# The dense part of a group's feed-forward moved into the next group's stage

### What does this kernel compute?

```python
# graph network, 4 steps
xc = x_ctx * mask
pl = lin(x_loc, w_pl); pc = lin(xc, w_pc)
xj = concat([x_loc, xc, pl * pc])
q, k, v = lin(xj, w_q), lin(xj, w_k) * lin(cmd, w_pk), lin(xj, w_v) * lin(cmd, w_pv)
prob = softmax(leaky(edge scores by type from q, k, adj))
x_ctx = lin(concat([xc, prob @ v]), w_mu)
y = lin(concat([x_loc, x_ctx]), w_cb)
# block on y
o = causal attention with 16 heads of 8
h = y + rmsnorm(o @ wo)
dense = h + rmsnorm((silu(h @ w1) * (h @ w3)) @ w2)          # 512 wide
sparse = rmsnorm(sum over the best 2 of 8 experts of gate * expert(y))   # each 128 wide
out = x + dense + sparse
```

### Which lines change?

The dense chunks 8 to 11 with their squares (`sq_f`) and the last norm (`last`) become a third kind of point, "d", that stage n runs for group n - 2. One more stage at the end holds them for the last group. The points of all kinds have a new order. In the new table the dense chunks lie beside graph step 0 and the loads of q and k, ahead of the first `scores`. Buffers that the dense part shares with the attention of the next group (PSUM banks 4 to 7, `pa`, `pat`) bring new waits, and the split halves of `h` get a buffer of their own, for which two others are made smaller.

```diff
 ORDER = """                      (new table, beginning and end; old one in the section above)
+pc.0    | vr.0
+pr.0    | lg.0 va.0 turn_y.0
+tt.0    | q_sb.0
+z0.0    |
+ax.0    | g1.8 k_sb.0
+vs.0    | choose.0 g1.9 g2.8 g2.9
+ap.0    | th.8
+n0.0    |
+z1.0    | g1.10 g2.10
+n1.0    | q.0
+pens.0  |
+s0.0    |
+e0.0    | k.0 th.9 g1.11
+mc.0    | th.10 h1.8 g2.11
+vx.0    |
+ue.0    |
+e1.0    |
+vp.0    |
+pt0.0   | th.11 h3.8
+mc.1    | h1.9
+s1.0    |
+pt1.0   | sq_f.0 exps.0 h3.9 exps.1 pat.0
+u.0     | h3.10 h1.10 exps.2 h1.11 pat.1 down.8
+xc.0    | down.9
+p0.0    | exps.3 h3.11 down.10
+p1.0    | pat.2 max.0
+mu.0    | max.1 down.11
+msg.0   | scores.0 exps.4
+pr.1    | scores.1
+vx.1    | turn.0 scores.2
+vp.1    | scores.3 turn.1 last.0 max.2 pat.3
...
+mu.3    | down.6
+p0.3    | down.7
+ue.3    | res.0
+xl.0    |
+msg.3   |
+xc.3    |
+cx.0    |
+cb.0    | norm_m.0
+yt.0    |

+def late(what, index):
+    return what in ("sq_f", "last") or what in ("h1", "h3", "th", "g1", "g2", "down") and index >= E
-def points(cond, ffn):
+def points(cond, ffn, tail):
...
+            if stage == "f" and late(what, int(index)):
+                stage = "d"
+            if {"c": cond, "f": ffn, "d": tail}[stage]:

-NCB = P + 512 + TY * P + 512
-VP = 32 + HD
+NCB = P + 512
+VP = 32
-        hth = qk_h[:, 0, :]
-        htl = qk_h[:, 1, :]
+        hts = sb("hts", [P, 2, W], F32R)
+        hth, htl = hts[:, 0, :], hts[:, 1, :]

             def tile_free(f, tile):
+                if tile in TAIL_TILES:
+                    i = TAIL_TILES.index(tile)
+                    if i >= 3:
+                        what, c = TAIL_TILES[i - 3]
+                        pe.wait_ge(S["g1_sb" if what == "h1" else "g2_sb"], at(f, NC, c))
+                    elif f < NG - 1 and i < 2:
+                        pe.wait_ge(S["lg_sb"], at(f + 1, 1, 0))
+                        pe.wait_ge(S["va_sb"], at(f + 1, GB, GB - 1))
+                    elif f < NG - 1:
+                        pe.wait_ge(S["qk_lo"], at(f + 1, 2, 1))
...
                 if c == E:
                     pe.wait_ge(S["mo_sb"], at(f, GB, GB - 1))
+                    if f < NG - 1:
+                        pe.wait_ge(S["qk_lo"], at(f + 1, 2, 0))
...
                 elif what == "q":
-                        pe.wait_ge(S["fo_sb"], at(f - 1, 1, 0))
+                        pe.wait_ge(S["mo_sb"], at(f - 1, GB, GB - 1))
                 elif what == "scores":
+                        if not first:
+                            pe.wait_ge(S[("g1_sb", "g2_sb")[u]], at(f - 1, NC, NC - 1))
                 elif what == "values":
+                    if u == 0 and not first:
+                        pe.wait_ge(S["fo_sb"], at(f - 1, 1, 0))
                 elif what == "turn":
+                    elif not first:
+                        pe.wait_ge(S["g2_sb"], at(f - 1, NC, NC - 2))
...
-    body(0, True, False, True)
-    body(1, True, True, True)
+    body(0, True, False, False, True)
+    body(1, True, True, False, True)
     for n in range(2, NG - 1):
-        body(n, True, True, True)
-    body(NG - 1, True, True, False)
-    body(NG, False, True, False)
+        body(n, True, True, True, True)
+    body(NG - 1, True, True, True, False)
+    body(NG, False, True, True, False)
+    body(NG + 1, False, False, True, False)
```

More of the change, by code:

```diff
@@ L68 @@
 ORDER = """
[L69 to L80, removed]
+pc.0    | vr.0
[9 more added lines that the diff above has]
+pens.0  |
 s0.0    |
-n0.0    |
+e0.0    | k.0 th.9 g1.11
+mc.0    | th.10 h1.8 g2.11
+vx.0    |
+ue.0    |
@@ L83 @@
 e1.0    |
-vx.0    | va.0
-pt0.0   |
 vp.0    |
-ue.0    |
+pt0.0   | th.11 h3.8
+mc.1    | h1.9
 s1.0    |
[L89 to L120, removed]
-pt1.1   |
-msg.1   | max.12 turn.10 scores.13 exps.11
-pc.2    | pat.10 turn.11 exps.12 pat.11
@@ L124 @@
[L124 to L141, removed]
-n1.2    |
-u.2     | th.2
-pt0.2   |
-p0.2    |
@@ L146 @@
[L146 to L158, removed]
-pens.3  |
[L160 to L169, removed]
+pt1.0   | sq_f.0 exps.0 h3.9 exps.1 pat.0
[6 more added lines that the diff above has]
+pr.1    | scores.1
+pc.1    |
+vx.1    | turn.0 scores.2
+vp.1    | scores.3 turn.1 last.0 max.2 pat.3
+ax.1    |
+ap.1    | values.0
+pens.1  | exps.5 scores.4 pat.4 turn.2 exps.6 values.1 scores.5 turn.3
@@ new lines @@
+vs.1    |
+s0.1    | scores.6 turn.4
+e0.1    | values.2 max.3 values.3
+tt.1    | scores.7 max.4 pat.5 max.5 max.6
+z0.1    | max.7 exps.7
+ue.1    |
+z1.1    | inv.0 turn.5
+s1.1    | scores.8
+u.1     | max.8
+e1.1    | values.4 turn.6 scores.9 pat.6
+mu.1    |
+n0.1    | values.5
+n1.1    | exps.8 gw.0 turn.7 values.6 scores.10 max.9
+p0.1    | pat.7 turn.8 values.7 max.10 exps.9 pat.8 exps.10 scores.11 pat.9 turn.9 inv.1
+pt0.1   | values.8
+pt1.1   |
+p1.1    | max.11 scores.12 exps.11 pat.10
@@ new lines @@
+mc.2    | turn.10 values.9
+msg.1   | scores.13 max.12
+xc.1    | turn.11 values.10 exps.12 pat.11
+ax.2    |
+pc.2    |
+vx.2    | max.13 scores.14
+pr.2    | turn.12 values.11
+ap.2    | max.14 exps.13 pat.12
+tt.2    |
+pens.2  | scores.15 exps.14 inv.2 turn.13 pat.13
+vp.2    |
+s0.2    | values.12 values.13 exps.15 turn.14
+s1.2    | pat.14 h1.0
+u.2     |
+e0.2    | max.15 th.0 turn.15 pat.15 mix.0 values.14 values.15 h3.0
+vs.2    |
+z0.2    | h1.1 inv.3
+e1.2    |
+p0.2    |
+z1.2    |
@@ new lines @@
+mc.3    |
+n0.2    | out_proj.0 th.1 h1.2 h3.1 sq_a.0 onT.0
+pt0.2   |
+p1.2    | g1.0 th.2 h3.2 h1.3 g2.0
+mu.2    | gw.1
+msg.2   |
+n1.2    |
+ue.2    | g1.1 g2.1
+pt1.2   | g1.2 norm_h.0 th.3 h3.3 down.0
+pc.3    | gw.2
+vx.3    | gw.3
+xc.2    | gw.4 h1.4 th.4 turn_h.0 down.1
+pens.3  |
+ax.3    |
+ap.3    |
+vp.3    | g1.3 gw.5 h3.4 g2.2
+pr.3    | g2.3 h1.5 h_parts.0 h3.5 g1.4 h1.6
+tt.3    | g2.4 th.5 gw.6 th.6
+s0.3    |
+vs.3    | h3.6 th.7 down.2 g1.5
+s1.3    | gw.7
+e0.3    |
+e1.3    | down.3 g1.6 h1.7 h3.7 g2.5
@@ L170 @@
+z0.3    | down.4 g2.6
 z1.3    |
+pt0.3   | g1.7 g2.7 sq_m.0 down.5
+n0.3    |
+pt1.3   |
 n1.3    |
-u.3     | h3.9 res.0 th.11 h3.10
-mu.3    | g1.9
-p1.3    | g2.9
-cx.0    |
[L176 to L182, removed]
-"""
-def points(cond, ffn):
+edges.0 |
+mu.3    | down.6
+p0.3    | down.7
+u.3     |
+p1.3    |
+ue.3    | res.0
+xl.0    |
+msg.3   |
+xc.3    |
+cx.0    |
@@ L191, in points @@
         for stage, name in [("c", x) for x in c.split()] + [("f", x) for x in f.split()]:
-            if cond if stage == "c" else ffn:
-                what, index = name.split(".")
+            what, index = name.split(".")
+            if stage == "f" and late(what, int(index)):
+                stage = "d"
+            if {"c": cond, "f": ffn, "d": tail}[stage]:
                 out.append((stage, what, int(index)))
@@ L200 @@
 TILES = (["invT"] + [(h, c) for c in range(4) for h in ("h1", "h3")] + ["ht"]
-         + [(h, c) for c in range(4, NC) for h in ("h1", "h3")])
+         + [(h, c) for c in range(4, E) for h in ("h1", "h3")])
+TAIL_TILES = [(h, c) for c in range(E, NC) for h in ("h1", "h3")]
 def tile_bank(tile):
-    return 4 + TILES.index(tile) % 3
+    return 4 + (TAIL_TILES if tile in TAIL_TILES else TILES).index(tile) % 3
 def build(nc, xT, xN, adj, msk, setup_w, wts, splits, norms, cst_bf, cst_f, out):
@@ L341, in va_heads @@
             return va_pad[:, b, :].rearrange("p (g r c) -> p g r c", g=4, r=4)[:, :, :, 0:HD]
+        sel_in = onT[:, :].bitcast(BF16)
         idb = cb[:, 0:P]
@@ L346, in build @@
         o = P + 512
-        sel_key = cb[:, o:o + TY * P].rearrange("k (y j) -> k y j", y=TY)
-        o += TY * P
-        sel_qry = cb[:, o:o + 512]
+        sel_key = sel_in[:, 0:TY * P].rearrange("k (y j) -> k y j", y=TY)
+        sel_qry = sel_in[:, TY * P:TY * P + 512]
         S = {}
@@ L364, in build @@
             "inv_sb", "invT_sb",
-            "hh_sb", "htl_sb", "g1_sb", "g2_sb", "mo_sb", "fo_sb", "ffn_dve", "yh_sb", "va_sb", "yn_sb", "qk_hi",
+            "hh_sb", "htl_sb", "g1_sb", "g2_sb", "mo_sb", "fo_sb", "ffn_dve", "tail_dve", "yh_sb", "va_sb", "yn_sb", "qk_hi",
             "q_out", "k_out", "q_in", "k_in", "kd_zero", "lge_sb", "gate_sb", "gates_out", "gates_in", "pa_sb", "pat_sb", "onT_sb", "ss_sb", "hth_sb", "th_sb", "gw_sb",
@@ L388, in build @@
         bias_q, bias_k = pn[:, 0, :], pn[:, 1, :]
-        DVE_COND, DVE_FFN = T * (1 + 2 * 1), 18
+        DVE_COND, DVE_FFN, DVE_TAIL = T * (1 + 2 * 1), 14, 4
         @block.sync
@@ L408, in _ @@
             for b in range(GB):
-                for width, to, at_ in ((TY * P, P + 512, P + 512), (512, P + 512 + TY * P, P + 512 + 16 * P)):
-                    sp.dma_start(cb[32 * b:32 * b + 32, to:to + width],
+                for width, to, at_ in ((TY * P, 0, P + 512), (512, TY * P, P + 512 + 16 * P)):
+                    sp.dma_start(sel_in[32 * b:32 * b + 32, to:to + width],
                                  cst_bf[32 * b:32 * b + 32, at_ + b * width:at_ + (b + 1) * width]).then_inc(S["weights_in"], 16)
@@ L417, in _, with iteration @@
```

(81 more changed lines are left out.)

### What does the profiler show before the change?

One profiled execution on the slowest core, in us unless ns is written; L12 is line 12 of the kernel. 1 busy time (PEld: TensorE's weight loads), 2 busy tenths in 40 slices (PEclk: granted clock), 3 DMA queues, 4 the chain that ended last, 5 costly groups with the idle time before them and its releaser, 6 DMA issues.

```text
span 957.5 us, 16616 instructions
## 1 busy us (share of the span) xinstructions
PE 817.3 (85%) x5864; PEld 561.6 (59%) x5934; DVE 618.0 (65%) x1166; ACT 512.3 (54%) x2032; POOL 167.7 (18%) x237
## 2 busy tenths in 40 slices
PE   5778699997999699995999889996999979992886
PEld 3335356754577456763677556774567555771465
DVE  4554567765776666764686756766677657763454
ACT  2232398246853388243973378443972468431952
POOL 3210001320033000330023200330013200330033
PEclk9798799998999799997999989998999989996898
DMA  7001720027200840017200371009200271009200
GB/s 253 12 1 42 135 90 2 12 89 89 89 12 1 177 89 1 12 51 127 89 2 12 113 98 57 12 1 177 89 1 13 91 76 79 1 1 154 90 1 12
DMA packets 49139, 58.66 MB, mean 61 GB/s; under 512 B 35360, under 2 KB 36256, under 8 KB 45856
## 3 DMA queue, kind: packets, MB, share of 16 engines
q1 hardware_dynamic: 49056, 57.58, 26.5%
HBM read 46.96 MB, written 10.62 MB: 60 GB/s over the span
## 4 chain that ended last, share of the span: by engine, by line
PE 54%; DVE 15%; ACT 14%; DMA 8%; issue 5%; POOL 2%; SPq 2%; POOLq 0%; DVEq 0%; ACTq 0%
PE ps L477 48%; ACT pa L1137 10%; DMA kd<-k_dram 6%; PE ps L718 3%; DVE pexp L870 3%; DMA k_dram<-qk_l 2%; DVE nmx L991 2%; POOL gg L1227 1%; DVE lk L883 1%; ACT pat L1144 1%; PE ps L611 1%; SPq L450 1%; DVE lk L873 1%; DVE gg L959 1%; DVE pat L948 1%
## 5 line engine op out<-in xcount | busy, mean ns | idle before, releaser
L1137 ACT ACTIVATE pa<-ps,nmx 128x128 f32<-128x128 f32 x512 | 186.2, 415 | 51.7 <-DVE nmx L991 51.0
L1227 POOL TENSOR_TENSOR gg<-gg,gate_w 128x512 f32<-128x512 f32 x64 | 83.7, 1310 | 422.9 <-DVE gg L959 324.0
L991 DVE TENSOR_REDUCE nmx<-ps 128x4 f32<-128x512 f32 x128 | 87.1, 681 | 107.2 <-PE ps L477 105.1
L1137 ACT ACTIVATION_READ_ACCUMULATOR pa<-ps,nmx 128x1 f32 x512 | 129.7, 255 | 0.0
L1079 ACT ACTIVATE pexp<-lk,neg_mx 128x128 f32<-128x128 f32 x128 | 50.5, 398 | 145.5 <-DVE neg_mx L875 145.5
L1159 ACT ACTIVATE pa<-ps 128x512 f32<-128x512 f32 x96 | 57.0, 594 | 114.1 <-PE ps L477 113.1
L477 PEld LDWEIGHTS ps<-wt,gg 128*128 128x128 f32 x768 | 93.9, 191 | 13.2 <-issue 4.7
L477 PE MATMUL ps<-kd,qa 128*128 128x512 f32 x128 | 77.9, 612 | 27.5 <-DMA kd<-k_dram 23.9
L477 PE MATMUL ps<-wt,gg 128*128 128x128 f32 x768 | 97.1, 277 | 2.9 <-POOL gg L1227 1.5
L870 DVE TENSOR_REDUCE pexp<-ps 128x256 f32<-128x1024 f32 x64 | 78.2, 1222 | 27.3 <-PE ps L477 27.3
L948 DVE SCALAR_TENSOR_TENSOR pat<-pa,ps 128x512 f32<-128x512 f32 x96 | 65.6, 683 | 45.6 <-ACT pa L1159 45.5
(11 more groups left out here) (162 smaller groups left out, 1560.7 us busy)
## 6 DMA issues: line engine op xcount, KB each, us to landing
gate_w<-gates_dram SPq DMA_DIRECT2D x8, 2048.0 KB, 8.1
qa<-q_dram SPq DMA_DIRECT2D x16, 512.0 KB, 4.2
kd<-k_dram SPq DMA_DIRECT2D x32, 256.0 KB, 6.1
xt<-xT_dram SPq DMA_DIRECT2D x8, 256.0 KB, 4.9
mb<-msk_dram SPq DMA_DIRECT2D x8, 256.0 KB, 3.2
ad<-adj_dram SPq DMA_DIRECT2D x8, 256.0 KB, 4.1
xn<-xN_dram SPq DMA_DIRECT2D x8, 256.0 KB, 4.5
q_dram<-qk_h SPq DMA_DIRECT2D x8, 256.0 KB, 3.6
```

The lines of the kernel that those rows point to most:

```text
L991: dve.tensor_reduce(nmx[:, u % 2, :], ps[:, 4 + u % 2, :].rearrange("p (g j) -> p g j", g=4), AX_X, ALU.max, negate=True).then_inc(S["nmx_ ...
L1137: act.activation(pa[:, u % 2, g, :], ps[:, 4 + u % 2, g * P:(g + 1) * P], ACT.Exp, bias=nmx[:, u % 2, g:g + 1], accum_out=sums[:, u // 4, ...
L1227: pool.tensor_tensor(gw[:, e % 2, :], g2[:, e % 3, :], gate_w[:, e, :], ALU.mult).then_inc(S["gw_sb"], 1)
```

### What were the times without the change?

| what | value |
|---|---|
| time, median of 2 runs | 961.1 us (955.65 to 966.55) |
| profiled execution | 959.33 us, span in the trace 957.5 us |
| PE busy | 817.3 us, 85% of the span |
| DVE busy | 618.0 us, 65% |
| ACT busy | 512.3 us, 54% |
| POOL busy | 167.7 us, 18% |
| DMA queue q1 | 57.58 MB, 26.5% of 16 engines' span |
| chain that ended last | PE 54%, DVE 15%, ACT 14%, DMA 8% (of it `kd<-k_dram` 6%), issue 5%, POOL 2% |

### What was expected?

TensorE was taken as the bound late in a stage, with some 7.5 us idle in the opening. From 961 us, 24 off for six stages, 10 off for the first and 6 added for the last gave 933 us, range 910 to 960.

### What happened to the run time?

Run time went down by 7.0%.

The changed kernel takes 898.85 us (median of 11 runs, 888.61 to 905.96) against 960.28 us before (10 runs): a ratio of 0.9296, 95% interval 0.9249 to 0.9343. The ratio leaves disturbed runs out, so it is a little lower than that of the two medians. The forecast was 933 us, 910 to 960. The profiled execution took 895.89 us, with a span of 894.1 us in the trace.

A forecast was written before the change was run, and what follows sets the result against it.

The forecast's parts named there:

- What bounds the parts of a stage: Full stage: TensorE bounds it late, busy 9.93 of 10 us; in the first 20 us it works only 12.55 us.
- I count not 7.5 but 4 us saved per stage: Opening of each full stage: 7.5 us idle on TensorE, but DVE holds matmuls up; 4 us saved, 24 over six.
- the terms for the first and the last stage: First stage with a block ends about 10 us sooner; last block stage gets some 6 us longer.
- The size of the dense part: Eight tiles at 1.24 us and four downs at 1.01 us: about 14 us of TensorE per group.
- the clock of 0.72 in the opening: First 20 us of a stage: part of TensorE's 12.55 us of work runs at a granted clock of 0.72.
- The strongest way to the other side: DVE's in-order queue starts attention over 14 us later; 4 us lost per stage, 981 us; chance of slower 0.11.

### Why the forecast had the direction and missed the size

The gain of 61 us has two causes of similar size, and the forecast priced only the first. The dense part (chunks 8 to 11 of the feed-forward) costs nothing in the opening of a stage and had cost time at its end; and the new order of the other points leaves TensorE waiting less, with or without a dense part. In what follows the opening of a stage goes from `yt`, the last result of a graph network, to the first `scores` matmul, the end from the attention's last exponential to the next `yt`, and a full stage is one of the six between the first and the last stage with a block.

A full stage went from 109.5 to 99.6 us; six of them make 59.7 of the 63.4 us between the two traces. With the dense part left out of both kernels a full stage takes 104.6 us in the kernel before and 100.9 in the changed one. So the dense part cost 4.9 us of a full stage at its old place and nothing at the new one, where the stage is 1.3 us shorter with it: 6.2 of the 9.9 us. The other 3.7 us come with no dense part at all. The split is not sharp. With the move, the new order up to the first scores, the old one behind them and the dense part's last norm placed early, a full stage took 106.2 us; counted that way 3.3 us are the move's and 6.6 the order's. By whole times the two kernels without the dense part take 0.957 and 0.915 of the time before, so about 4 of the 7% in all go with the rest of the change and 3 with the dense part's place.

- **What bounds the parts of a stage: right.** The forecast had TensorE as the bound late in a stage and idle in its opening while q and k go through memory. The trace of the kernel before has the end 98% busy (49.90 of 50.90 us) and the opening 69% (14.85 of 21.40 us).
- **The step that failed: "I count not 7.5 but 4 us saved per stage", because the opening would grow and DVE would hold matmuls up.** It is 9.9 us, and it falls short twice. First, the dense part's new place alone is worth 6.2 us by the kernels without it: the opening hardly grew, from 22.1 to 22.8 us with the dense part in it, and without the dense part it stayed at 23.2. The opening's length is set by graph step 0 and by the way of k, so work put there is free until it fills the gaps; leaving the dense chunks out raised TensorE's waits for these two from 23 to 75 us in the whole run. With DVE busy for 18.42 of 22.50 us in the new opening, TensorE was still busy for 22.14. Second, the new order of the other points had no term in the sum; it is 3.7 us a stage. With 6.2 in place of 4 the sum would be 961 - 37 - 10 + 6 = 920 us, still inside the 910 to 960 of the forecast; six times 3.7 us more make it 898, beside the 898.85 us measured. That it comes so close is luck, as the terms for the first and the last stage were off by some 2 and 3 us, in opposite directions.
- **The size of the dense part was wrong as well: 14 us.** That came from adding up busy times of interleaved groups of matmuls, 1.24 us a tile. Matmuls of the changed kernel's opening, in order of time:

```profile
603.59 0.63 PE L485 MATMUL ps<-hts,hi_w 128*128 128x512 f32 x2
604.05 0.40 PE L485 MATMUL ps<-hts,lo_w 128*128 128x512 f32 x1
604.29 0.60 PE L485 MATMUL ps<-pen,cb 128*128 128x512 bf16 x2
...
610.01 1.95 PE L485 MATMUL ps<-wt,gg 128*128 128x128 f32 x16
611.80 0.38 PE L619 MATMUL ps<-ident,lk 128*128 128x128 f32 x2
```

  From start to start a tile of three matmuls takes 0.70 us and two `down` take 1.79: 8 x 0.70 + 4 x 0.90 = 9.2 us in all. Busy times count the overlap twice: the first pair here ends at 604.22 us, the next matmul starts at 604.05. The Trainium skill, page "Trainium Kernel Development and Optimization", section "Performance Expectations", warns that matmul busy time is a bad metric for how close a kernel is to roofline, because matmuls are pipelined; the trace agrees that it is a bad measure, 1.24 us by busy time against 0.70 from start to start.
- **Idle time was counted, the slow clock was not.** The forecast named the clock of 0.72 in the opening and gave it no price. With hardly a wait left in the opening the clock is at 1.00 in all six full stages, 2.4 GHz; in the opening before it had a mean of 0.83, so part of that opening ran at 1.2 GHz. For the same 4370 matmuls TensorE's busy time in the six full stages fell from 591.6 to 580.0 us, 1.9 us a stage. As an estimate from these rows, the opening before had 6.6 us of idle time (14.85 busy of 21.40) and these 1.9 us as room, nearly all of the 9.2 us that moved in.
- **The new order of the other points: not in the forecast, and needed.** With the dense part left out of both kernels the end of a stage is 44.5 us in the old order and 41.2 in the new; waits of TensorE for POOL's gated products (8.4 us in six stages) and for DVE's `g2` products (3.7) are gone. With the move put into the old order by hand the kernel took 956.3 us, 0.9% less than before: dense tiles ahead of the transposes of graph step 0 made the opening 26.0 us long, and the late last norm held the attention up. With the new order up to the first scores and the old order behind them it took 942.1 us, and with the last norm moved ahead of a score reduction 934.4 us. The new order without the move took 979.6 us, with places for the dense points at the end that were chosen by hand. How much the new order of attention and of experts each give was not separated, nor what the changed buffers do, though the move by hand in the old order had these too and its full stage stayed at 109.5 us.
- **The strongest way to the other side, one in-order queue on DVE that delays the attention, is real, but a matter of places.** The move put into the old order by hand shows it: TensorE waited 1.7 and 1.0 us for dense products in one opening. There, and with the new order only up to the first scores, it also waited 2.4 us in a full stage for the last norm. In the order that was used the wait for the last norm is gone, and no wait for a dense product in a full stage is longer than 0.3 us.
- **The terms for the first and the last stage were near.** Forecast 10 us less and 6 us more; measured 8.3 less (111.1 to 102.8) and 3.1 more (96.4 to 99.5).

### What carries over to other kernels?

The price of moved work is by how much it lengthens the part it goes to, not its busy time: where a part's length is set by a round trip through memory or a chain on another engine, count the whole gap and the half-speed matmuls around it as room. Take the time of matmuls from start to start in the order of time, not from sums of busy groups. A change that moves work and brings a new order along is two changes: leave the moved work out of both kernels, and what is left between them is the order's (here 3.7 of 9.9 us per stage). In this program, whose engines take their points in order, the move placed by hand in the old order gave 0.9%, and 7% came only with the points around it placed anew: look for the one late producer that each new shared buffer waits for.

### What did the runs show of the hardware?

A late transfer cost more than its wait. In one stage of the kernel with the move, the old order behind the first scores and the last norm early, TensorE waited 3.64 us for k; the granted clock then read 0.50 (1.2 GHz) and 0.71 in the next two stretches of 4 us, and the stage took 109.1 us against 103.4 where k came in time, with TensorE busy for 99.2 us against 96.4 for as many matmuls. The Trainium skill, page "TensorE: Matmul & The Clock Gate", section "Loop structure matters more than you think", has a long wait for a DMA ahead of every matmul drop the clock to half; the trace agrees, 0.50. In the changed kernel the dense part in the opening also keeps the clock up: without it the clock of the opening has a mean of 0.85 and the full stages run from 97.6 to 102.4 us; with it, 1.00 and 99.3 to 100.2 us. It is no sure guard, as the stage with the late k had its dense part in the opening too.
